# Limiting rounded weights on POOL instead of DVE, with w_down's steps moved, in a one-core attention and feed-forward kernel

## The edit

POOL limits each rounded weight to -1..1 itself, in an instruction right behind the rounding; DVE no longer does. For w_down the sum of absolute values goes from half step 44 to 52, the sum over partitions and the mean from 46 to 54, the rounding from 54 to 55, and its two blocks of transposes and copies from 60 and 62 to 62 and 66.

```diff
-ACT_WS, PE_W, DVE_W, POOL_WQ, DVE_WQ = (-8, 22, 44), (3, 26, 46), (3, 26, 46), (22, 28, 54), (25, 34, 58)
-WB = {28: 0, 32: 1, 36: 2, 40: 3, 60: 4, 62: 5}
+ACT_WS, PE_W, DVE_W, POOL_WQ = (-8, 22, 52), (3, 26, 54), (3, 26, 54), (22, 28, 55)
+WB = {28: 0, 32: 1, 36: 2, 40: 3, 62: 4, 66: 5}
 WB_ON_DVE = (3, 5)
...
-                if m in DVE_WQ:
-                    k = DVE_WQ.index(m)
-                    dve.wait_ge(s_wr, k + 1)
-                    dve.tensor_scalar(w_sb[:, k, :], w_sb[:, k, :], ROUND_LOW - 1.0, ROUND_LOW + 1.0, ALU.max,
-                                      ALU.min).then_inc(s_wq, 1)
...
                     pool.wait_ge(s_wm, k + 1)
                     pool.tensor_scalar(w_sb[:, k, :], w_sb[:, k, :], winv[:, k:k + 1], ROUND_LOW, ALU.mult,
                                        ALU.add).then_inc(s_wr, 1)
+                    pool.wait_ge(s_wr, k + 1)
+                    pool.tensor_scalar(w_sb[:, k, :], w_sb[:, k, :], ROUND_LOW - 1.0, ROUND_LOW + 1.0, ALU.max,
+                                       ALU.min).then_inc(s_wq, 1)
```

## The program it belongs to

```python
def weight_quant(w):
    s = 1.0 / jnp.clip(jnp.mean(jnp.abs(w)), EPS, None)
    return jnp.clip(jnp.round(w * s), -1.0, 1.0) / s

def ffn(x, w_gate, w_up, w_down, ln_weight):
    h = silu(bit_linear(x, w_gate)) * bit_linear(x, w_up)
    return bit_linear(rms_norm(h, ln_weight), w_down)

x = x + xattn(layernorm(x), ctx, ctx, gamma)      # 8 heads
x = x + ffn(layernorm(x), w_gate, w_up, w_down, ln_weight)
```

## Baseline

| | |
|---|---|
| time, median of 3 (lowest to highest) | 212.44 us (212.18 to 213.44) |
| the profiled execution's own time | 212.44 us |
| its span, first to last instruction | 210.6 us |
| busy: PE, DVE, ACT, POOL | 156.8, 158.3, 134.6, 114.8 us |
| mean granted clock of PE, of full speed | 0.933 |
| share of w_down's load in the chain that ended last | 5% |
| POOL's a_sig of tiles 0, 1, 2 in that chain | 67.60, 86.36, 105.15 us |

### Profiler output for the unedited kernel

One profiled execution on the slowest core, in us unless ns is written; L12 is line 12 of the kernel. 1 busy time (PEld: TensorE's weight loads), 2 busy tenths in 40 slices (PEclk: granted clock), 3 DMA queues, 4 the chain that ended last, 5 costly groups with the idle time before them and its releaser, 6 DMA issues.

```text
span 210.6 us, 4307 instructions
## 1 busy us (share of the span) xinstructions
PE 156.8 (74%) x1374; PEld 90.5 (43%) x1382; DVE 158.3 (75%) x288; ACT 134.6 (64%) x270; POOL 114.8 (55%) x290
## 2 busy tenths in 40 slices
PE   0003846929799698998989898899989977953864
PEld 0002335615455345654555464556446534422322
DVE  5778974574869599879978997998898893364381
ACT  4106255755677786788688778869777786862331
POOL 4038367028313678658676865875386266276140
PEclk9999975885999999999999999999999999997595
DMA  5935863975213430522243052315000000000000
GB/s 153 268 108 173 247 218 89 387 216 159 52 28 96 134 77 2 185 73 74 68 162 80 28 166 79 89 38 191 27 1 5 29 2 7 25 0 3 25 0 25
DMA packets 15707, 19.95 MB, mean 95 GB/s; under 512 B 2597, under 2 KB 14005, under 8 KB 14677
## 3 DMA queue, kind: packets, MB, share of 16 engines
q1 hardware_dynamic: 11397, 14.43, 22.9%
q10 hardware_dynamic: 4288, 5.24, 7.8%
HBM read 15.20 MB, written 4.19 MB: 92 GB/s over the span
## 4 chain that ended last, share of the span: by engine, by line
PE 27%; POOL 26%; DMA 12%; issue 12%; DVE 9%; ACT 6%; SPq 5%; ACTq 1%; POOLq 1%; DVEq 0%
PE psO L480 6%; POOL hw L323 5%; PE psB L464 5%; DMA w_sb<-in_L_ffn_w_down_dram 5%; PE psA L450 5%; POOL hq L1034 4%; DMA q_stack<-mt 3%; PE psG L586 3%; DVE h L869 3%; PE psG L549 3%; DVE gu L858 2%; ACT th L690 2%; SPq L360 2%; DMA k_scratch<-k_parts 2%; POOL hrms L1017 2%
## 5 line engine op out<-in xcount | busy, mean ns | idle before, releaser
L779 DVE TENSOR_REDUCE mneg<-psA 128x2 f32<-128x512 f32 x128 | 82.3, 679 | 12.4 <-PE psA L450 11.9
L620 ACT ACTIVATE probs<-psB 128x512 f32<-128x512 f32 x128 | 73.1, 596 | 18.4 <-PE psB L464 17.8
L450 PE MATMUL psA<-k_stack,q_stack 120*128 120x256 bf16 x256 | 52.4, 294 | 17.4 <-DMA q_stack<-q_scratch 17.4
L464 PE MATMUL psB<-q_stack,k_stack 128*128 128x256 bf16 x256 | 50.2, 281 | 5.3 <-DMA q_stack<-mt 3.4
L450 PEld LDWEIGHTS psA<-k_stack,q_stack 120*128 120x128 bf16 x256 | 22.8, 104 | 31.9 <-issue 24.7
L480 PE MATMUL psO<-probs,vt 128*32 128x256 f32 x512 | 35.1, 393 | 1.0 <-ACT probs L620 1.0
L464 PEld LDWEIGHTS psB<-q_stack,k_stack 128*128 128x128 bf16 x256 | 22.9, 101 | 18.0 <-ACT probs L620 5.8
L323 POOL TENSOR_TENSOR hw<-h,lnw 128x512 f32<-128x512 f32 x15 | 19.2, 1280 | 19.7 <-DVE h L869 12.0
L480 PEld LDWEIGHTS psO<-probs,vt 128*32 128x32 f32 x512 | 13.5, 110 | 13.8 <-issue 6.8
L858 DVE SCALAR_TENSOR_TENSOR gu<-th,psG 128x512 f32<-128x512 f32 x15 | 10.3, 688 | 9.2 <-ACT th L690 9.2
L690 ACT ACTIVATE th<-psG,tscale 128x512 f32<-128x512 f32 x15 | 10.3, 689 | 6.6 <-PE psG L549 6.6
(11 more groups left out here) (138 smaller groups left out, 257.5 us busy)
## 6 DMA issues: line engine op xcount, KB each, us to landing
k_stack<-k_scratch SPq DMA_DIRECT2D x21, 192.0 KB
q_stack<-q_scratch SPq DMA_DIRECT2D x21, 192.0 KB
q_scratch<-q_parts SPq DMA_DIRECT2D x24, 64.0 KB, 2.2
k_scratch<-k_parts SPq DMA_DIRECT2D x21, 64.0 KB, 2.1
w_sb<-in_L_ffn_w_gate_dram ACTq DMA_DIRECT2D x1, 1024.0 KB, 6.4
w_sb<-in_L_ffn_w_up_dram ACTq DMA_DIRECT2D x1, 1024.0 KB, 6.3
w_sb<-in_L_ffn_w_down_dram ACTq DMA_DIRECT2D x1, 1024.0 KB, 9.7
out_dram<-y_sb SPq DMA_DIRECT2D x8, 128.0 KB, 1.8
```

What stands on the lines that cost most here:

```text
L450: mm = pe.matmul(psA[n % A_BANKS][:, qt * L:(qt + 1) * L], q_stack[0:A_ROWS, t % NBUF, bh, qt * P:(qt + 1) * P], k_stack[0:A_ROWS, t % NBU ...
L464: mm = pe.matmul(psB[b % 2][:, lt * L:(lt + 1) * L], k_stack[:, t % NBUF, bh, lt * P:(lt + 1) * P], q_stack[:, t % NBUF, bh, :], start=Tru ...
L620: act.activation(probs[:, b % RING, :], psB[b % 2][:, :], ACT.Exp, scale=SCALE).then_inc(s_exp, 1)
L779: dve.tensor_reduce(mneg[:, k % MBUF, QT * (bh % HALF):QT * (bh % HALF + 1)], psA[n % A_BANKS][:, :].rearrange("p (q l) -> p q l", q=QT), ...
```

## A guess before measuring

The chain of waits from w_down's load to tile 0's output, 27 to 64 us, was taken to bound the kernel. 212.44 + 1.0 gave 213.4, less 0.2 for DVE's freed time: 213.2 us, range 210.9 to 215.0.

## Measured

New time over old: 1.090, so slower.

| | before | after |
|---|---|---|
| time, median | 212.31 us (4 runs) | 231.14 us (4 runs, 230.03 to 232.31) |
| ratio, 95% interval | | 1.090 (1.080 to 1.100) |
| profiled execution, span | 210.6 us | 228.7 us |
| busy: PE, DVE, ACT, POOL | 156.8, 158.3, 134.6, 114.8 us | 163.9, 154.3, 134.3, 134.6 us |
| POOL's a_sig of tiles 0, 1, 2 | 67.60, 86.36, 105.15 us | 86.35, 105.07, 123.81 us |

A forecast was written before the change was run, and what follows sets the result against it.

The forecast's parts named there:

- the price of the new instruction: POOL's limiting of w_down, on the serial chain from 52.5 us: put at 1.98 us, the same as the rounding.
- the first two limitings would hide: Limiting of the first two weights on POOL: hidden behind PE's wait for the row maxima near 33 us.
- w_down ready near 57.8 us, 0.3 us late: Limited w_down ready near 57.8 us, so its transposes start there instead of at 57.46: +0.3 us.
- The prediction's terms for this chain: w_down: absolute sum from 50.4, ending 2.1 later; sum and mean 1.0, rounding 1.98, POOL's limiting 1.98 us.
- the later steps give about as much as they take: w_down's steps: waits of 2.15, 2.56 and 1.50 us removed, not all gained; tile 0's normalised output about 1.0 us late.
- the priced 1.0 less 0.3: Tile 0's normalised output about 1.0 us late altogether, of which 0.3 us is w_down's transposes starting later.
- tile 0's output transposes 0.3 to 0.7 us late: First weight copy, 1.02 us, behind tile 0's output copy on ACT at step 62; output transposes need its bank.
- the second copy: Weight copy of 0.69 us, with the transposes it waits for, now ahead of DVE's normalising at step 66.
- The 0.2 us taken off for VectorE's freed time: Deduction of 0.2 us from the 213.4 us sum, for DVE's time freed.
- The danger: Stalls near 48 and 51 us put PE at its lower clock through tile 0's end: another 1.5 us, about 215.0 us.

## Review

### Why the prediction was wrong

**The main cause.** POOL's limiting of a 128x2048 weight takes 7.1 us, where DVE's takes 1.2 to 1.6, and TensorE waits for all three. With maximum and minimum replaced by a multiply and add, in the same place on the same tile, the instruction takes 1.90 us and the kernel 213.34 us, which can't be told from before (ratio 0.997 to 1.007); with the limiting as it is, it takes 231.14. Three times the difference, 3 x (7.08 - 1.90) = 15.5 us, is most of these 17.8 us. The traces show where it enters: against the kernel with the multiply and add, the changed one is 5.24 us late at the first weight's transposes (36.23 against 30.99 us), 15.92 at w_down's (72.84 against 56.92) and 18.67 at tile 0's normalised output (81.24 against 62.57). The last 2.75 us are TensorE's lower clock, told below. Behind tile 0 the kernel with the multiply and add loses some 1.6 us that the changed one does not, so that less than 18.67 us is left at the end.

**The step that failed: the price of the new instruction.** The prediction put POOL's limiting at 1.98 us, the rounding's duration on the same engine and tile. The engine, the shape and the type were the same, but the operation was not: the rounding multiplies and adds, the limiting takes a maximum and a minimum. On POOL either of these alone makes the instruction 3.7 to 3.8 times as long as a multiply and add (7.14 us with maximum, 7.09 with minimum, 1.90 with neither). The right price would have given three additions of over 5 us on a serial chain, and a clearly slower kernel.

A sign of it stood in the trace of before, in POOL's rows by line and form. There L989 takes a maximum and multiplies, L1003 multiplies and adds, both on one element per partition with two constants (columns: busy us, mean ns of one, idle time before):

```profile
L989 POOL TENSOR_SCALAR a_inv<-a_max 128x1 f32<-128x1 f32 x7 | 1.8, 262 | 7.1 <-DVE a_max L847 7.1
...
L1003 POOL TENSOR_SCALAR hscale<-hscale 128x1 f32<-128x1 f32 x8 | 1.5, 192 | 0.7
```

The maximum's form was 70 ns longer already at one element. It is a weak sign: L1013, a multiply and add with one scalar per partition, is as much longer at one element,

```profile
L1013 POOL TENSOR_SCALAR hvar<-ssq,hscale 128x1 f32<-128x1 f32 x8 | 2.1, 267 | 0.8
```

and yet the rounding, which has that form, takes only 1.97 us over the whole weight, against 1.90 with two constants. So the rows of before could say that the forms are not one price, but not that the difference grows with the length.

The Trainium skill's GPSIMD Engine Reference, section "Engine selection", advises VectorE for elementwise add, multiply and maximum on a tile, and calls GpSimd with one input roughly line-rate. For multiply and add the traces agree (1.90 us for 2048 elements, 0.93 ns each); for maximum they do not (7.14 us with maximum and a multiply, 3.49 ns each), and the measurement decides. Its advice to leave such work on VectorE holds here with more force: 7.1 us against 1.2.

**Fell with it: the first two limitings would hide.** The prediction let them disappear behind TensorE's wait for the row maxima near 33 us. At 1.90 us each this is nearly so: TensorE waits 1.23 us for the first weight, and its next wait for the row maxima is 1.30 us instead of 1.76. At 7.1 us TensorE waits 6.84 and 3.94 us, and the work behind TensorE moves with it. The normalised input of tile 3, which ScalarE now takes in its order ahead of w_down's absolute sum, comes at 58.15 instead of 47.95 us, so 10.2 us are lost before that sum begins.

**Fell with it: w_down ready near 57.8 us, 0.3 us late.** Its transposes started at 72.84 us instead of 57.46. The prediction's terms for this chain (absolute sum from 50.4, then 2.1, 1.0, 1.98 and 1.98 us) add up to 57.46 and not to 57.8; 0.3 us of it have no term. With a multiply and add in place of the limiting the chain from the start of the absolute sum to the transposes took 7.33 us (49.59 to 56.92), where the terms give 7.06 and the prediction 7.4, so its length was sound but for the price of the limiting.

**Held in kind, not in its parts: the later steps give about as much as they take.** The prediction saw the removed wait for w_down's load come back behind the exponentials and behind the weight copies that now stand ahead of tile 0's output. With the later steps alone and DVE limiting, the kernel took 213.19 us (ratio 0.997 to 1.006). TensorE's waits for the absolute sum and for the limiting shrank by 0.98 and 1.16 us; a wait of 2.35 us for an exponential was new, and the one at the output transposes grew by 0.83. From w_down's first transposes to tile 0's normalised output it took 5.65 us instead of 5.01, so these copies cost 0.64 us, near the priced 1.0 less 0.3. But the prediction had tile 0's output transposes 0.3 to 0.7 us late, and they started 3.46 us behind w_down's first ones (57.21 to 60.67), where it was 3.52 before: all of the cost is the second copy, ahead of the normalising. And with a multiply and add in place of the limiting the absolute sum began at 49.6 us, not near 50.4, and w_down was ready 0.9 us before the forecast, so tile 0's normalised output came 0.1 us late (62.57 against 62.47 us) and not 1.0. The 0.2 us taken off for VectorE's freed time stand on no row, and no run separates them. That 213.2 us was foretold and 213.34 measured without the slow operation is therefore in part luck, and no proof of the sum.

**The danger was named, but its cause was not.** The prediction's slow case was TensorE at its lower clock through tile 0's end, 1.5 us more, about 215 us. That did happen, but behind the waits for POOL and on top of them. From w_down's first transposes to tile 0's normalised output TensorE was granted 0.50 of full speed, and the stretch took 8.40 us; with the multiply and add, and the same order of steps, it was granted 1.00, and the stretch took 5.65. Where the limiting alone was moved and w_down's steps stayed as they were, the kernel took 226.86 us, and the same stretch 6.7 us (70.76 to 77.44) at 0.73. So the later steps, which cost nothing measurable by themselves, add about 3.6 us of span beside the slow limiting: w_down's transposes start 2.1 us later (72.84 against 70.76), and behind them the weight copies stand in a path that runs at the lower clock throughout, 1.7 us longer. This split rests on one profiled run of each.

### What to carry to other kernels

When work moves to another engine, price it from a row of that engine with the same operation, not only with the same shape and type; where there is no such row, say so and give that term a wide range. A small instruction of the same form can show that the prices differ, but not by how much over a wide tile. On GpSimd, leave maximum and minimum over wide tiles to VectorE; a multiply and add cost 0.93 ns per element of a row there, either of these 3.5. And before freeing an engine, ask whether it was the one waited for: taking 4.0 us of limiting from VectorE gained nothing measurable even when its replacement took 1.90 us each.

### What the runs showed of the hardware

- A tensor-scalar instruction on GpSimd over 128x2048 f32 took 1.90 us with multiply and add, 7.14 with maximum and multiply, 7.09 with minimum and multiply, and 7.07 to 7.12 with maximum and minimum. One such operation sets the speed of the whole instruction; the second one added nothing. Why the engine is slow at them, no run shows.
- The same wait did not always bring the same clock. With the multiply and add, PE waited 2.00 us for ACT ahead of tile 0's input transposes, exactly as before, but its next feed-forward matmuls ran at the lower clock (granted 0.83 from 68 to 78 us against 1.00). Tile 1's a_sig then followed tile 0's after 20.36 us, not 18.76: those 1.6 us are more than the whole 1.4 us by which this kernel's profiled span (212.0 us) exceeds that of before. The kernel with the later steps alone did the same (2.00 us of wait, granted 0.83, then 20.35 us). What sets it off, no run shows. PE's timeline, before and then with the multiply and add:

```profile
71.08 0.28 PE L534 MATMUL psU<-ident_h,aq 128*128 128x128 f16 x2 [2.00 <-ACT vt L731]
...
72.78 0.59 PE L549 MATMUL psU<-wgT,aT 128*128 128x512 bf16 x2
```

```profile
71.18 0.29 PE L534 MATMUL psU<-ident_h,aq 128*128 128x128 f16 x2 [2.00 <-ACT vt L731]
...
73.48 1.06 PE L549 MATMUL psU<-wgT,aT 128*128 128x512 bf16 x2
```

- The duration hardly depends on what else runs: the three limitings took 7.12, 7.07 and 7.08 us, while TensorE was busy for 0.42, 3.28 and 2.85 us of them and VectorE for 1.50, 2.77 and 2.77.
